# First key head's attention weights, cached rows and rope tables of a four-block layer loaded and split another way

### What is the reference?

```python
q = rmsnorm(x @ Wq.T, q_norm_w)        # 32 heads of 128
k = rmsnorm(x @ Wk.T, k_norm_w)        # 8 key heads of 128
v = x @ Wv.T
pos = cache_seqlens[:, None] + arange(128)
q, k = rope(q, pos), rope(k, pos)
kc, vc = k_cache[block_table], v_cache[block_table]   # 16 pages of 32 rows
scores = q @ concat(kc, k).T * SCALE   # 512 cached keys + 128 new ones
scores = where(valid, scores, -1e30)
x = x + (softmax(scores) @ concat(vc, v)) @ Wo.T
# then x = x + block1(x), x + block2(x), x + feed_forward(x)
```

### Which lines change?

The first group's weights get a buffer of their own, `boot_raw` (in the memory of `pt_pair`), and come in seven transfers with no wait between them: key and value columns in two pieces of 512, query columns in four of 512, output columns in one of 2048. VectorE alone splits x of sequence 0 and the first six pieces; ScalarE and GpSimd split the seventh. Group 0's `w_high` and `w_low` are gone, and with them VectorE's and GpSimd's work on piece 7 in step 0. Steps 0 and 1 get their cached rows by indirect transfers of GpSimd, four for each step, 128 rows in each; a small host table (`page_at`) and one VectorE operation give the row numbers. Row loads of `trig` stand one by one in the memory of `kt_raw`; tables are made for sequence 0 before step 0, for 1 and for n + 2 within the steps. Sequence 0's `wnorm` and `trig` are issued by ScalarE, as is the identity. VectorE rotates q of step 0 alone, and `q_rotate` and `k_rope` subtract where the table held a negated sine.

```diff
+BOOT_COLS = [(WKV, WKV + HID), (WKV + HID, WWO)] + [(j * HID, (j + 1) * HID) for j in range(DC)]
...
             load_x(0, 0)
-            load_w(0, 0)
-            load_w(1, 1)
-            sp.dma_start(ident[:], t["ident"]).then_inc(s_const, 16)
...
-            for m in range(2, 4):
-                sp.wait_ge(w_lo, m - 1)
-                load_w(m, m % 2)
-            for b in range(B):
-                sp.dma_start(trig[:, b, :], t["trig"][ds(lengths[b], S), :]).then_inc(s_trig, 16)
-            sp.dma_start(wnorm, t["wnorm"].partition_broadcast(P)).then_inc(s_trig, 16)
-            for m in range(4, PIECES):
-                sp.wait_ge(w_lo, m - 1)
-                load_w(m, m % 2)
-                if m == 5:
-                    load_kv(0, 0)
-                    load_x(1, 1)
-                if m == 6:
-                    load_kv(1, 1)
+            for j, (lo, hi) in enumerate(BOOT_COLS):
+                sp.dma_start(boot_raw[:, lo:hi], t["w_boot"][:, lo:hi]).then_inc(s_boot[j], 16)
+            load_x(1, 1)
+            sp.dma_start(boot_raw[:, WWO:GW], t["w_boot"][:, WWO:GW]).then_inc(s_boot[len(BOOT_COLS)], 16)
...
+            load_trig(sp, 1, lengths[1], s_trig1)
+            load_w(PIECES, 0)
+            for b in range(2, B):
+                load_trig(sp, b, lengths[b], s_trig)
             sp.wait_ge(x_lo, 1)
             load_x(2, 0)
...
             sp.dma_start(acc[:], t["x"].rearrange("b s n -> s b n")).then_inc(s_acc0, 16)
...
-            x_low(0, 0)
-            for m in range(QKV_PIECES + 1):
-                w_low(m, m % 2)
+            def load_rows(n, chunks):
+                for c in chunks:
+                    pool.indirect_dma_start(kv_raw[:, n, c, :], None, t["kv"].rearrange("g a s n -> (g a s) n"),
+                                            bass.IndirectOffsetOnAxis(ap=row_at[:, n, c:c + 1], axis=0)).then_inc(s_rows[n], 16)
+            pool.wait_ge(rows_known, 1)
+            load_rows(0, range(KC - 1))
             pool.wait_ge(halves, 1)
             k_norm(0)
-            q_rotate(0)
             q_norm(0, 0)
+            load_rows(1, range(KC - 1))
+            pool.wait_ge(qt_lo, 1)
             x_low(1, 1)
-            w_low(PIECES - 2, 0)
+            for j in range(REP):
+                boot_out_low(j)
...
             def pt_high(n, h):
                 act.wait_ge(t_done, REP * n + h + 1)
+                if n == 0 and h == 0:
+                    act.wait_ge(boot_out_lo, REP)
...
+            load_trig(act, 0, first_length[0], s_trig0)
+            act.dma_start(ident[:], t["ident"]).then_inc(s_const, 16)
             copy_kv(0, 0)
             copy_q(0)
             square_q(0)
+            kt_high(0)
+            boot_out_high(0)
+            boot_out_high(1)
+            qt_high(0)
             x_high(1, 1)
-            qt_high(0)
-            kt_high(0)
+            boot_out_high(2)
+            boot_out_high(3)
             steps(step)
...
+            def boot_split(j):
+                lo, hi = BOOT_COLS[j]
+                dve.wait_ge(s_boot[j], 16)
+                dve.tensor_scalar(w_pair[:, 0, lo:hi], boot_raw[:, lo:hi], 1.0, None, ALU.mult).then_inc(boot_hi, 1)
+                dve.wait_ge(boot_hi, j + 2)
+                dve.tensor_tensor(w_pair[:, 1, lo:hi], boot_raw[:, lo:hi], w_pair[:, 0, lo:hi].bitcast(F32),
+                                  ALU.subtract).then_inc(boot_lo, 1)
...
+            for j in range(len(BOOT_COLS)):
+                boot_split(j)
+            make_tabs(0)
+            k_rope(0, 0)
+            q_times_cos(0)
+            dve.tensor_tensor(q_sin[:], q_sb[:], tabs[:, 0:1, 1, :].broadcast_to([P, REP, D]), ALU.mult).then_inc(q_msin, 1)
...
+            kt_low(0)
+            qt_low(0)
...
-            make_mask(0)
-            dve.wait_ge(tab_done, 1)
-            k_rope(0, 0)
-            q_times_cos(0)
-            qt_low(0)
-            kt_low(0)
-            w_high(PIECES - 2, 0)
+            make_mask(0)
 
             def step(n, par, x=True, w=True):
...
                 if first:
-                    w_high(PIECES - 1, 1)
+                    make_tabs(1)
...
+                if n + 2 < B:
+                    make_tabs(n + 2)
...
+                    if n == 0:
+                        pe.wait_ge(boot_lo, c + 3)
...
+                    if n == 0 and c % 2 == 0:
+                        pe.wait_ge(boot_lo, c // 2 + 1)
...
-            pe.wait_ge(s_const, 48)
             project_kv(0, 0)
             project_q(0, 0)
+            pe.wait_ge(s_const, 16)
```

More of the change, by code:

```diff
@@ L109, in build @@
         v_pair = [sb(f"v_pair{i}", [P, 2, KC, D], F32R, where=att) for i in range(2)]
+        boot = ExitStack()
+        trig = sb("trig", [P, B, D], where=boot)
+        boot.close()
         kt_raw = sb("kt_raw", [P, 2, CACHE], where=att)
@@ L112, in build @@
         qt_pair = sb("qt_pair", [P, 2, REP, P], F32R, where=att)
+        boot_raw = sb("boot_raw", [P, GW], where=boot)
+        boot.close()
         pt_pair = sb("pt_pair", [P, 2, REP, KC, P], F32R, where=att)
@@ L131, in build @@
         rsum = sb("rsum", [P, REP], where=att)
+        wnorm = sb("wnorm", [P, 2, D], where=att)
+        page_at = sb("page_at", [P, 2, 2, KC - 1], I32, where=att)
+        row_at = sb("row_at", [P, 2, KC - 1], I32, where=att)
         seq_i = sb("seq_i", [P, B], I32, where=att)
         seq_f = sb("seq_f", [P, B], where=att)
-        trig = prob[:, 0:2, :].rearrange("p a n -> p (a n)")[:, 0:B * D].rearrange("p (b d) -> p b d", b=B)
-        wnorm = prob[:, 2, 0:2 * D].rearrange("p (a d) -> p a d", a=2)
         att.close()
@@ L222, in build @@
         s_const = sem("s_const")
-        s_trig = sem("s_trig")
+        s_seq = sem("s_seq")
+        s_page, rows_known = sem("s_page"), sem("rows_known")
+        s_rows = [sem(f"s_rows{i}") for i in range(2)]
+        s_trig0, s_trig1, s_trig = sem("s_trig0"), sem("s_trig1"), sem("s_trig")
+        s_boot = [sem(f"s_boot{i}") for i in range(len(BOOT_COLS) + 1)]
+        boot_hi, boot_lo, boot_out_hi, boot_out_lo = sem("boot_hi"), sem("boot_lo"), sem("boot_out_hi"), sem("boot_out_lo")
         s_acc0 = sem("s_acc0")
@@ L313, in product, with w_count, kv_landed, load_pages @@
             return e.matmul(dst, lhs(1), rhs(0), start=False, stop=last)
+        def w_count(m):
+            return m - PIECES + 1
+        def kv_landed(n):
+            return (s_rows[n], 16 * (KC - 1)) if n < 2 else (s_kvin[n % 2], 16 * NPP * (n // 2))
+        def load_pages(e, b):
+            _, pages = nc.values_load_multi_w_load_instructions(
+                t["pages"][ds(b), :], engines=[e.engine], min_val=0, max_val=PAGES - 1,
+                skip_runtime_bounds_check_because="page numbers are below PAGES")
+            return pages
+        def issue_page(e, g, par, j, page, at=0):
+            a = PSIZE * (j % 4)
+            e.dma_start(kv_raw[a:a + PSIZE, par, j // 4, at:2 * D],
+                        t["kv"][ds(g), ds(page), :, at:2 * D].rearrange("g a s n -> s (g a) n")).then_inc(s_kvin[par], 16)
+        def load_trig(e, b, length, done):
+            e.dma_start(trig[:, b, :], t["trig"][ds(length, S), :]).then_inc(done, 16)
         def steps(step):
@@ L340, in load_kv @@
                 g, b = n // B, n % B
-                _, pages = nc.values_load_multi_w_load_instructions(
-                    t["pages"][ds(b), :], engines=[sp.engine], min_val=0, max_val=PAGES - 1,
-                    skip_runtime_bounds_check_because="page numbers are below PAGES")
+                pages = load_pages(sp, b)
                 if n >= BY_ROWS:
@@ L348, in load_kv @@
                         sp.wait_ge(s_gathered[(b - 2) % B // HB], 16 * NPP * HB)
+                        sp.wait_ge(tab_done, B)
                     sp.dma_start(kt_raw[:, par, :].rearrange("p (j s) -> p j s", s=PSIZE),
@@ L355, in load_kv @@
                 for j, page in enumerate(pages):
-                    a = PSIZE * (j % 4)
-                    sp.dma_start(kv_raw[a:a + PSIZE, par, j // 4, at:2 * D],
-                                 t["kv"][ds(g), ds(page), :, at:2 * D].rearrange("g a s n -> s (g a) n")).then_inc(s_kvin[par], 16)
+                    issue_page(sp, g, par, j, page, at)
                 if 2 <= n < BY_ROWS:
@@ L368, in _ @@
             load_x(0, 0)
-            load_w(0, 0)
-            load_w(1, 1)
-            sp.dma_start(ident[:], t["ident"]).then_inc(s_const, 16)
-            sp.dma_start(iota[:], t["iota"].partition_broadcast(P)).then_inc(s_const, 16)
-            sp.dma_start(seq_i[:], t["seqlens"].partition_broadcast(P)).then_inc(s_const, 16)
+            for j, (lo, hi) in enumerate(BOOT_COLS):
+                sp.dma_start(boot_raw[:, lo:hi], t["w_boot"][:, lo:hi]).then_inc(s_boot[j], 16)
+            load_x(1, 1)
+            sp.dma_start(boot_raw[:, WWO:GW], t["w_boot"][:, WWO:GW]).then_inc(s_boot[len(BOOT_COLS)], 16)
+            sp.dma_start(iota[:], t["iota"].partition_broadcast(P)).then_inc(s_seq, 16)
```

(144 more changed lines are left out.)

### What does the profiler show before the change?

How to read it: one execution, slowest core, us unless ns; L and a number is a source line. 1 busy time by engine, 2 the same in 40 slices (tenths; PEclk the granted TensorE clock), 3 DMA queues, 4 the chain that set the end, 5 groups by cost and what they waited for, 6 DMA issues and landing times.

```text
span 1444.6 us, 26952 instructions
## 1 busy us (share of the span) xinstructions
PE 1393.5 (96%) x8004; PEld 1210.6 (84%) x8004; DVE 1100.4 (76%) x2209; ACT 843.5 (58%) x2072; POOL 808.4 (56%) x801
## 2 busy tenths in 40 slices
PE   2899999999999999999999999999999999899999
PEld 1788888888888888888888888888888788688887
DVE  4788888888888888888888888888888566554544
ACT  1566666666666666666666667676676322433332
POOL 5555555555555666666666666666566320454342
PEclk9899999999999999999999999999999999999999
DMA  4433343333333322232322222222323440233441
GB/s 127 138 103 110 114 117 101 101 103 103 103 101 104 95 71 66 65 76 68 70 64 65 65 69 76 66 67 47 116 59 94 114 96 22 91 120 120 121 120 67
DMA packets 192705, 129.87 MB, mean 90 GB/s; under 512 B 119088, under 2 KB 159792, under 8 KB 190256
## 3 DMA queue, kind: packets, MB, share of 16 engines
q1 hardware_dynamic: 192560, 128.15, 32.1%
HBM read 125.24 MB, written 24.64 MB: 104 GB/s over the span
## 4 chain that ended last, share of the span: by engine, by line
PE 81%; SPq 12%; issue 3%; DVE 1%; DMA 1%; POOL 1%; ACT 1%; DVEq 0%
PE banks L311 19%; PE banks L312 19%; PE banks L313 19%; PE banks L1275 10%; PE banks L1252 8%; SPq L357 6%; SPq L341 3%; SPq L365 2%; PE banks L1216 2%; DMA w_raw<-in_w_att 1%; PE banks L1490 1%; PE banks L1504 1%; PE banks L1317 1%; PE banks L1443 1%; SPq L336 1%
## 5 line engine op out<-in xcount | busy, mean ns | idle before, releaser
L695 ACT ACTIVATE prob<-prob,nbias 128x640 f32<-128x640 f32 x256 | 210.4, 822 | 148.6 <-DVE nbias L908 148.6
L883 DVE TENSOR_TENSOR pt_pair<-banks,pt_pair 128x640 fp32r<-128x640 f32 x256 | 211.0, 824 | 108.3 <-ACT pt_pair L691 105.7
L908 DVE CUSTOM_DVE_ANT_0 prob<-banks,mask,q_rs 128x640 f32<-128x640 f32 x256 | 220.3, 879 | 42.8 <-PE banks L313 42.6
L1275 PE MATMUL banks<-w_pair,o_pair 128*128 128x512 f32 x768 | 224.1, 414 | 0.0
L691 ACT ACTIVATE pt_pair<-banks 128x640 fp32r<-128x640 f32 x256 | 179.3, 700 | 44.1 <-PE banks L1252 44.1
L311 PE MATMUL banks<-w_pair,x_pair 128*128 128x256 f32 (+1 forms) x512 | 179.1, 350 | 20.9 <-POOL w_pair L489 20.9
L1252 PE MATMUL banks<-ident,prob 128*128 128x128 f32 x1280 | 185.3, 276 | 3.5 <-DVE pt_pair L883 3.5
L1252 PEld LDWEIGHTS banks<-ident,prob 128*128 128x128 f32 x1280 | 147.4, 140 | 45.2 <-issue 33.2
L312 PE MATMUL banks<-w_pair,x_pair 128*128 128x256 f32 (+1 forms) x512 | 174.0, 340 | 0.0
L313 PE MATMUL banks<-w_pair,x_pair 128*128 128x256 f32 (+1 forms) x512 | 173.3, 339 | 0.0
L311 PE MATMUL banks<-kt_pair,qt_pair 128*128 128x320 f32 x512 | 164.9, 322 | 2.2 <-DVE kt_pair L883 2.2
(11 more groups left out here) (176 smaller groups left out, 3433.4 us busy)
## 6 DMA issues: line engine op xcount, KB each, us to landing
w_raw<-in_w_att SPq DMA_DIRECT2D x64, 320.0 KB, 3.2
w_raw<-in_fw SPq DMA_DIRECT2D x66, 256.0 KB, 3.3
x_raw<-in_xT SPq DMA_DIRECT2D x64, 256.0 KB, 3.2
kt_all<-in_kT SPq DMA_DIRECT2D x128, 128.0 KB, 2.5
kv_raw<-in_kv SPq DMA_DIRECT2D x416, 32.0 KB, 1.6
kt_raw<-kt_all SPq DMA_DIRECT2D x38, 256.0 KB, 3.0
kv_raw<-in_kv SPq DMA_DIRECT2D x608, 16.0 KB, 1.5
fb_all<-in_gu_b SPq DMA_DIRECT2D x32, 176.0 KB
```

What stands on the lines that cost most here:

```text
L695: act.activation(prob[:, h, :], prob[:, h, :], ACT.Exp, bias=nbias[:, h:h + 1], scale=-1.0, accum_out=psum_row[:, h:h + 1]).then_inc(exped, 1)
L883: dve.tensor_tensor(pair[1], src, pair[0].bitcast(F32), ALU.subtract).then_inc(lo_sem, 1)
L908: dve.tensor_tensor_reduce(out=prob[:, h, :].rearrange("p (a n) -> p a n", a=2), in0=score_ps[h % 2][:, :, 0:HALF], in1=mask[:, n % B, :]. ...
L1275: last = pe.matmul(misc_ps, o_pair[:, j, h, :], w_pair[:, k, ds(at + h * HID, HID)], start=i == 0, stop=i == 3 * REP - 1)
```

### What were the times without the change?

| | |
|---|---|
| median of 3 runs | 1445.12 us (1442.46 to 1446.32) |
| profiled execution | 1446.37 us, its span 1444.6 us |
| TensorE (PE) busy | 1393.5 us, 96% of the span |
| VectorE (DVE), ScalarE (ACT), GpSimd (POOL) busy | 1100.4, 843.5 and 808.4 us |
| PE busy, 0 to 20 us, 20 to 40 us | 0.00 us, 12.61 us |
| PE busy, 40 to 60 us, 60 to 80 us | 14.28 us, 19.80 us |
| PE busy, 80 to 100 us, 120 to 140 us | 19.81 us, 19.93 us |
| DVE busy, 80 to 100 us | 16.84 us |
| granted TensorE clock, 30 to 35 us and 35 to 40 us | 0.65 and 0.50 of full speed |
| transfers, 45 to 50 us | 329 GB/s, the 16 DMA engines 0.91 busy |

### Faster or slower?

The edit saved 0.96% of the run time.

The kernel with the change takes 1431.58 us (median of 4 runs, 1430.01 to 1432.72), the kernel before 1445.72 us on the same chip (4 runs, 1442.46 to 1447.65): a ratio of 0.9904, with a 95% interval of 0.9882 to 0.9925. That is 14.1 us less (10.8 to 17.1 by the interval). The forecast was 1427.6 us, in a range of 1421 to 1435.

A forecast was written before the change was run, and what follows sets the result against it. TensorE was taken to set the pace from 60 us on, leaving step 0's start and stalls in steps 0 and 1 to gain: 16.7 + 2.5 - 1.7 = 17.5 us less, so 1427.6 us, range 1421 to 1435.

The forecast's parts named there:

- the load of piece 7 in step 0: Step 0: VectorE no longer waits for piece 7 until 45.75 us; a gain of 2 to 3 us, 2.5 in the sum.
- cached rows come in time: Start: the cached rows, asked for near 4 us, should be there in time for the first scores.
- GpSimd's eight transfers: Steps 0 and 1, the strongest opposing case: several us each, rows some 10 us late twice, time 1449 us.
- the tables within the steps: Steps 0 to 6: a table on VectorE in each, part of a joint cost of 1 us or two.
- two other effects: Four output-weight subtractions on GpSimd ahead of step 0's own work, and TensorE's half clock; within the same 1 us or two.
- TensorE sets the pace from 60 us on: From 60 us on: only step 0's start and the stalls in steps 0 and 1 count.
- first scores at 18.5 to 19 us: Start: first scores at about 18.5 to 19 us instead of 35.56, 16.5 to 17 us earlier.
- the seven splits: Start, VectorE: a copy and a subtraction each, about 1.15 us, beginning near 4 us and ending near 12 us.
- the weights land faster than VectorE splits them: Start: x and six pieces, 1.8 MB, take about 6 us at 329 GB/s, so VectorE's splits are slower than the loads.
- TensorE's half clock: After TensorE's pause: a half clock, counted within the joint cost of 1 us or two.
- 16.7 us for the start: Start: the term in the sum for first scores coming 16.5 to 17 us earlier.
- net 0.8 us for the steps: Steps: 2.5 us gained from piece 7's load, less 1.7 us for tables, GpSimd's subtractions and the half clock.

### Why was the prediction right, and where a term was off?

**The measured outcome comes from the start.** The change makes the kernel 14.1 us faster, and the traces have the two kernels 14.25 us apart when the first scores start (35.56 against 21.31 us) and 14.16 us apart at the addition of step 7's attention, called "after step 7" below. The main cause is the route of the first group's weights: with that part alone, pages again by SyncE and all tables again ahead, the kernel took 1437.65 us against 1444.5 us, and its trace led by 10.15 us after step 7. The place is shown by the trace; the size is less sure, as the times give 6.9 us (4.0 to 9.4) for it. The prediction named this wait first (20.9 us of TensorE for the weights, now 7.9 us), and rightly expected two further effects: the load of piece 7 in step 0 no longer holds VectorE, and cached rows come in time. GpSimd's eight transfers, which it feared at several us each, took 0.94 to 1.35 us each.

**The pages by GpSimd give 3.9 to 4.0 us, which the prediction had not priced by themselves.** With only the pages back on SyncE, ahead of the output weights in its queue, the kernel took 1436.9 us and led by 10.27 us after step 7. SyncE was busy for 7.83 us with 16 issues, after some 4 us of reading page numbers, and the output weights queued behind them. The four transfers of GpSimd for step 0 start 1.25 to 1.52 us apart (4.14 to 9.12 us in all), in a stretch in which GpSimd had nothing else to do. The four for step 1 weren't free: they ran until 23.45 us, and the low part of x of sequence 1, whose inputs were there at 21.26 us, began behind them at 23.47. The Trainium skill says of the same matter ("Trainium Kernel Development and Optimization", Key Constraints) that the queues share the DMA engines and that issuing from several of them saves only the sequencer's issue time. The trace agrees as far as it goes: what SyncE is spared is the 7.83 us of issues and the reading ahead of them, and 3.9 us of that reach the end.

**The tables row by row give nothing.** With all eight made ahead of step 0 (1432.55 us), the first scores came 4.25 us later, but step 0 made up 1.19 us of it, steps 1 to 5 took 17.47 us each and not 18.08, and after step 7 the two were 0.01 us apart. The prediction gave the tables within the steps, together with two other effects, 1 to 2 us of cost; the price is 1.19 us in step 0 and 0.61 us in each of five steps, 4.25 us, as much as they save. The premise behind the small price, that TensorE sets the pace from 60 us on, didn't hold for these steps: the chain of waits in them runs mostly through VectorE, with the 1.01 us of a table on it. With the tables ahead VectorE had waited 4.1 us for scores between 60 and 180 us, with them in the steps 1.2 us, so only a part of their work fell into waits.

**The missed term: first scores at 18.5 to 19 us, measured 21.31.** The prediction had the seven splits end near 12 us and the table follow at 12.5. A split took 1.07 us in most cases, less than the 1.15 assumed. What follows was right too: table, rotation of k, rotation of q, and transposes with the split of q took 1.0, 0.9, 2.1 and 2.7 us, where 1, 1, 2.1 and 2.5 were assumed. What failed was the step that the weights land faster than VectorE splits them, taken from a rate of 329 GB/s. From 3 to 6 us the transfers ran at 187 and 165 GB/s; the first piece came at 6.63 us, a wait of 1.73 us, and the splits ended at 13.29 us. Then the row load of trig, for which the prediction had no term at all, held the table until 14.63 us (1.33 us). Both go back to one small load: with wnorm, 128 copies of 1 KB, issued behind the six pieces instead of at 1.18 us ahead of most of them, the rate was 376 and 311 GB/s, neither wait was left, and the first scores came at 19.49 us. They would have come earlier still, but the cached rows then held TensorE until 15.71 us. Laying each piece out as one unbroken block changed nothing of note (first piece in use at 6.24 us, first scores at 21.19 us).

**The terms of the steps: a sum that came near by luck.** The prediction added 2.5 us for piece 7's load and took off 1.7 us. The lead grows by 0.9 us between the first scores and step 0's addition, and falls by 1.0 us up to step 7's. Both gains and costs behind this were larger. With the weights part alone the lead grew by 2.9 us in step 0, of the size forecast for piece 7, and by 2.1 us in steps 1 to 7, for which the prediction had no term: before, TensorE waited 2.2 us there for pages, and with the change it doesn't. Against that stand the 4.25 us of the tables. Another cost is GpSimd's run of four subtractions for the output weights: without them the kernel took 1429.1 us, and the lead grew by 0.97 us. TensorE's half clock, the third cost named, isn't shown to be one: the granted clock was 0.50 around the first scores in both kernels, from 32 to 41 us before and from 19 to 25 us after. In sum, the prediction's 17.5 us was 3.4 us too much: 16.7 us for the start were 14.25, and its net 0.8 us for the steps were -0.1.

### What carries over to other kernels?

A start is priced by asking, load by load, when it lands in the company that it will have: the rate read from one busy stretch didn't hold for the first microseconds here, and one small broadcast load ahead of most of the large ones halved it. An engine that only issues transfers has a time line of its own; 16 issues of half a microsecond delay everything queued behind them, also for engines that never touch those pages. What such an engine is spared at the start can show later: its loads for the next steps come sooner. Work moved out of the start into steps is free only if the engine that does it has slack there; a TensorE that is 98% busy doesn't prove that VectorE has any.

### What did the runs show of the hardware?

The load of wnorm slows the others far more than its 128 KB would need. While it was under way together with the pieces, the core's transfers ran at 187 and 165 GB/s with the DMA engines 0.72 and 0.75 busy; without it at 376 and 311 GB/s. With wnorm issued later, a slow stretch came later too: 166 GB/s from 7.5 to 9 us, when VectorE had no longer to wait for pieces. The row load of trig profited as well: ScalarE issued it at 3.85 instead of 7.00 us, and all that stands between ScalarE's work before and this issue is the read of the sequence length from device memory. Not every broadcast does this: that of iota, 128 copies of 2 KB, issued by SyncE at 5.90 us in the kernel after and landed some 8.8 us later, ran among the other transfers while they moved at 369 to 427 GB/s from 6 to 15 us. Whether the cause is the size of the copies, the second queue, or that all copies read the same 1 KB wasn't tried.

A VectorE operation that starts under a run of GpSimd operations can wait for more than one of them. The normalisation of 0.55 us began at 25.92 us, 1.21 us into a run of four subtractions of 1.26 us each that ended at 29.75, and it ended at 30.11 us; with the subtractions cut to one column each it took 0.55 us. The Trainium skill says in "SBUF — State Buffer", Who interferes with whom, that the two engines share a pair of ports under an exclusive lock and that the one that comes second blocks until the first is done; the trace agrees that VectorE is blocked whole and not slowed in proportion, and it stayed blocked over the starts of three further GpSimd operations. That isn't always so: in the two kernels with the pages on SyncE the same operation began some 3 us into the same run and took 0.97 and 1.22 us; with tables ahead it took 3.40 us, to the end of the run again. What decides when VectorE gets its turn stays open.
